# Second cross-attention: the scaling of the probabilities divided between VectorE and GpSimd

### Which function is being tuned?

```python
qh = (q @ Wq).reshape(B, N, NUM_HEADS, HEAD_DIM).transpose(0, 2, 1, 3)
...
scores = jnp.einsum('bhnd,bhmd->bhnm', qh, kh) * scale
attn = jax.nn.softmax(scores, axis=-1)
out = jnp.einsum('bhnm,bhmd->bhnd', attn, vh)
out = out.transpose(0, 2, 1, 3).reshape(B, N, INNER)
return out @ Wo + bo
```

### What was edited?

GpSimd multiplies heads 12 to 15 by the reciprocals of their sums, in its own turn between the reciprocal root of the first norm and the second pair of gathers. It first waits for the reciprocals of that tile (`s_rd`) and for the normalised input of the tile two further on (`s_cn`). VectorE multiplies heads 0 to 11. TensorE's transposes wait for both.

```diff
+        OWN = 3 * H // 4
+        s_rest = sem("probs_rest")
...
                     t = j - 1
                     if 0 <= t < NT:
                         cnorm.pool(pool, t, t % 2)
+                    t = j - 3
+                    if 0 <= t < NT:
+                        pool.wait_ge(s_rd, t + 1)
+                        if t + 2 < NT:
+                            pool.wait_ge(s_cn, t + 3)
+                        nc.gpsimd.tensor_tensor(ex[:, t % 2, OWN:, :], ex[:, t % 2, OWN:, :],
+                                                rden[:, t % 2, OWN:].unsqueeze(2).broadcast_to([P, H - OWN, S]), ALU.mult)\
+                            .then_inc(s_rest, 1)
                     t = j
                     if t < NT:
                         gather(t, K // 2, K)
...
                         pe.wait_ge(s_nrm, t + 1)
+                        pe.wait_ge(s_rest, t + 1)
                         pe.wait_ge(s_ev, 2 * t)
...
                         dve.wait_ge(s_rd, t + 1)
-                        nc.vector.tensor_tensor(ex[:, r % 2, :, :], ex[:, r % 2, :, :],
-                                                rden[:, r % 2, :].unsqueeze(2).broadcast_to([P, H, S]), ALU.mult).then_inc(s_nrm, 1)
+                        nc.vector.tensor_tensor(ex[:, r % 2, :OWN, :], ex[:, r % 2, :OWN, :],
+                                                rden[:, r % 2, :OWN].unsqueeze(2).broadcast_to([P, OWN, S]), ALU.mult).then_inc(s_nrm, 1)
```

### What did one profiled run look like?

How to read it: one execution, slowest core, us unless ns; L and a number is a source line. 1 busy time by engine, 2 the same in 40 slices (tenths; PEclk the granted TensorE clock), 3 DMA queues, 4 the chain that set the end, 5 groups by cost and what they waited for, 6 DMA issues and landing times. The chain is left out here.

```text
span 1157.0 us, 15636 instructions
## 1 busy us (share of the span) xinstructions
PE 951.9 (82%) x4821; PEld 606.5 (52%) x4821; DVE 553.7 (48%) x1400; ACT 430.8 (37%) x990; POOL 515.7 (45%) x681
## 2 busy tenths in 40 slices
PE   2466888887669996989999993899995399999996
PEld 1223344343346774767777771566664156666664
DVE  5344455555347774932222223899983422222221
ACT  2114455554415543855555551222230222222221
POOL 0414354442325553003984434566630346666663
PEclk9859899998879997969999997999997599999999
DMA  5326233331100002214444444433312622222221
GB/s 164 99 79 209 62 86 85 82 85 34 42 1 19 20 20 92 78 32 133 139 139 137 139 131 153 134 118 95 98 51 100 239 37 44 45 42 44 46 44 13
DMA packets 60783, 98.62 MB, mean 85 GB/s; under 512 B 12960, under 2 KB 49632, under 8 KB 60064
## 3 DMA queue, kind: packets, MB, share of 16 engines
q1 hardware_dynamic: 44960, 69.00, 19.1%
q0 software_dynamic: 15600, 28.23, 10.8%
q10 hardware_dynamic: 144, 0.39, 0.1%
HBM read 68.09 MB, written 30.21 MB: 85 GB/s over the span
## 5 line engine op out<-in xcount | busy, mean ns | idle before, releaser
L1914 DVE COPY el_hT<-el_h 128x128 f32<-128x128 f32 (+1 forms) x134 | 54.7, 408 | 300.4 <-PE el_h L1862 300.4
L1740 POOL DMA_INDIRECT el_xg<-rows_l,FROM x118 | 113.9, 965 | 147.0 <-PE el_x L1844 123.6
L1831 PE MATMUL el_gu<-gate_up_sb_l,el_xT 128*128 x312 | 142.0, 598 | 1.8 <-ACT el_xT L1886 1.8
L579 ACT ACTIVATE sa_pT<-sa_ps_unit 128x512 f32<-128x512 f32 (+1 forms) x176 | 92.2, 559 | 106.8 <-PE sa_ps_unit L462 106.3
L1880 ACT ACTIVATE el_sil<-el_gu 128x128 f32<-128x128 f32 (+1 forms) x134 | 49.6, 370 | 219.4 <-PE el_gu L1831 219.4
L1831 PE MATMUL el_gu<-shared_weights,el_xT 128*128 x380 | 109.7, 412 | 3.3 <-ACT el_xT L1886 1.5
L330 POOL TENSOR_SCALAR_AFFINE_SELECT sa_pT<-sa_pT 128x256 f32<-128x256 f32 (+1 forms) x96 | 45.5, 482 | 131.7 <-ACT sa_pT L579 131.7
L637 DVE CUSTOM_DVE_ANT_0 sa_masked<-sa_ps_s,sa_mask 128x384 bf16<-128x384 f32 (+1 forms) x128 | 75.1, 620 | 40.5 <-PE sa_ps_s L447 40.4
L462 PE MATMUL sa_ps_unit<-sa_stack 99*128 99x512 bf16 (+3 forms) x256 | 65.3, 312 | 34.8 <-DMA sa_stack<-sa_mrow 34.4
L1831 PEld LDWEIGHTS el_gu<-gate_up_sb_l,el_xT 128*128 128x128 f32 x312 | 56.8, 192 | 59.5 <-issue 59.5
L1831 PEld LDWEIGHTS el_gu<-shared_weights,el_xT 128*128 128x128 f32 x380 | 66.0, 193 | 40.8 <-issue 35.5
(11 more groups left out here) (237 smaller groups left out, 1854.9 us busy)
## 6 DMA issues: line engine op xcount, KB each, us to landing
sorted_y_l<-el_yg SPq DMA_DIRECT2D x95, 128.0 KB
split_keys<-sa_parts SPq DMA_DIRECT2D x16, 384.0 KB, 2.5
sa_stack<-split_keys SPq DMA_DIRECT2D x32, 192.0 KB
shared_weights<-gate_up_l SPq DMA_DIRECT2D x1, 4352.0 KB, 13.3
sa_stack<-split_keys SPq DMA_DIRECT2D x32, 128.0 KB
rows_l<-x_xn SPq DMA_DIRECT2D x32, 128.0 KB, 1.7
shared_weights<-down_l SPq DMA_DIRECT2D x8, 512.0 KB, 4.1
down_sb_l<-down_l SPq DMA_DIRECT2D x1, 2176.0 KB, 8.2
```

The lines of the kernel that those rows point to most:

```text
L579: nc.scalar.activation(pT[j][:, lo:hi, :], unit[n % 3][:, :(hi - lo) * w].rearrange("p (h t) -> p h t", h=hi - lo), ACT.Exp).then_inc(s_ex, 1)
L1740: nc.gpsimd.indirect_dma_start(xg[:, t % R, :], None, g.rows[m.name], bass.IndirectOffsetOnAxis(ap=g.FROM[:, t - first:t - first + 1], axi ...
L1831: last = nc.tensor.matmul(gu_ps[r % 2][:, n:n + w], xT[:, r % 2, c, :], gate_up[:, e_mid, c, n:n + w], start=c == 0, stop=c == CC - 1)
L1914: nc.vector.tensor_copy(hT[:, r % 2, :, :].rearrange("p c n -> p (c n)"), h_ps[:, :I]).then_inc(s_he, 1)
```

### How long did it take before?

| What | Value |
|---|---|
| Time, median of 3 runs | 1152.71 us (1150.26 to 1158.35) |
| Profiled execution, time / span | 1158.83 us / 1157.0 us |
| Busy in the span: PE, DVE, ACT, POOL | 82%, 48%, 37%, 45% |
| Busy in 735 to 855 us, PE | 111.22 of 120 us |
| Busy in 735 to 855 us, DVE | 113.46 of 120 us |
| Busy in 735 to 855 us, ACT | 32.54 of 120 us |
| Busy in 735 to 855 us, POOL | 73.08 of 120 us |
| Granted TensorE clock in 735 to 855 us | 1.00 |

### Did it help?

The edit cost 0.57% of the run time.

The changed kernel takes 1163.0 us (median of 9 runs, 1159.01 to 1167.31) against 1155.79 us of the kernel before in 9 runs (1150.26 to 1161.55). The ratio is 1.0057, with a 95% interval of 1.0037 to 1.0078: slower by some 0.6%, which is 6.6 us by the ratio and 7.2 us by the medians.

A forecast was written before the change was run, and what follows sets the result against it. VectorE was taken to set the pace; of at most 0.31 us a tile saved, a later GpSimd root left 0.1 to 0.2, or 2 us over the stage. The forecast was 1151 us, with a range of 1146 to 1159.

The forecast's parts named there:

- What bounds the stage: Second cross-attention's steady stretch: VectorE sets the pace, busy 113.46 of 120 us, with TensorE close behind.
- What VectorE saves: VectorE's scaling without four of sixteen heads: at most 0.31 us a tile, 4.9 us over 16 tiles.
- How far GpSimd is shifted: GpSimd's gather behind the new piece: begins near 790.05 instead of 788.38, some 1.65 us later.
- When the reciprocal root is ready: GpSimd's root moves from 792.18 to 793.85, VectorE needs it at 793.76; 0.1 to 0.2 of 0.31 us is left.
- The forecast gain of some 2 us: Whole second cross-attention stage: some 0.1 to 0.2 us left a tile, 2 us over the stage.
- The transposes: TensorE's transposes start some 0.4 us later than 789.54, which fits inside the 1.02 us of idle time behind them.
- The rival that was named: Gathers issued 1.65 us later land too late for VectorE's combining: half a microsecond lost in 14 turns, 1160 us; no separate chance.

### Why was the prediction wrong?

**What bounds the stage.** The prediction said that VectorE sets the pace there. That was right for the kernel before: it waited for no engine between 745 and 845 us. After the change VectorE waits 6.5 us in the same stretch, all of it for the reciprocal root of the second layer norm. GpSimd computes that root in two operations, a small add (128x1) and a power.

**What VectorE saves.** At most 0.31 us a tile were forecast. The scaling of twelve heads takes a median of 0.98 us (0.96 in two other runs, where the add ran ahead of it) instead of 1.22, so 0.24 to 0.27 us. This was near.

**How far GpSimd is shifted.** The forecast was that the new piece, which GpSimd runs between two pairs of gathers, moves the gather behind it by 1.65 us. Before, that gather began 0.27 us ahead of VectorE's first normalisation in the turn; after, 1.33 us behind its start: 1.60 us. The piece itself took 0.61 us, with 0.74 forecast. The shift was right.

**When the reciprocal root is ready: the step that failed.** The prediction moved the root by the same 1.65 us, to end about as late as VectorE needs it, and left 0.1 to 0.2 us a tile as gain. It carried GpSimd's operations over with their old lengths. In the trace, the root ends 2.36 us later by the same count (5.89 us behind the start of the first normalisation instead of 3.53), because the 128x1 add that is its first half took 0.92 us instead of 0.19. The shift had put it behind the start of VectorE's scaling, and it was held until that scaling ended.

**The main cause, outright.** The kernel takes 1163.0 us instead of 1155.79 because that small add on GpSimd now falls beside VectorE's scaling of the probabilities, which reads two tensors in SBUF. It is held until the scaling ends, 0.92 us instead of 0.19, and VectorE then waits 0.65 us a turn for the root.

With the change left as it is and only VectorE's reciprocals moved to PSUM, so that its scaling has one input in SBUF (at the price of a second reciprocal), the add took 0.196 us, the wait went, and the kernel took 0.9976 of the time before (0.9959 to 0.9993), instead of 1.0057. The difference is 0.81%, or about 9.4 us of 1155.99, and the second reciprocal, 0.14 us a turn, is already paid in it. With VectorE scaling all sixteen heads and GpSimd's piece running for nothing, the scaling and the add both grew by 0.27 us and the ratio was 1.0091: the add ends when VectorE's operation ends.

The page "SBUF — State Buffer" of the Trainium skill, in its section "Who interferes with whom", says that a VectorE instruction with two inputs in SBUF contends with a GpSimd instruction that reads SBUF, since its second input comes through the read interface that the two engines share. The trace agrees: the add took 0.92 us beside a scaling from SBUF and 0.196 us beside the same scaling with one input in PSUM.

**What is luck in the sum.** The forecast gain of some 2 us lies near the 2.8 us that the kernel gained with the reciprocals in PSUM. That is no proof of the sum: there the scaling saves 0.27 us a turn and a second reciprocal takes 0.14 us back, whereas the forecast saved up to 0.31 us and lost part of it to a late root. The forecast also counted from 1152.71 us, the median of three runs, and nine runs of the same kernel gave 1155.79. So of the 12.0 us between the forecast of 1151 and 1163.0, some 3.1 lie in the base, 1.7 are the gain that did not come, and 7.2 are the loss.

**The transposes.** They were to be later by 0.4 us and to fit into TensorE's idle time. They did: the score matmuls behind them still waited 0.63 us for ScalarE in the changed kernel, where they had waited 1.02 us.

**The rival that was named.** It gave 1160 us, 7.3 us over the base, by gathers that land too late for VectorE. The loss measured, 7.2 us, is as large by chance, for it did not come that way: in the ten turns between 745 and 845 us VectorE never waited for a gather.

### What carries over to other kernels?

When work is moved to GpSimd, look not only at how long the piece takes but at what the shift puts beside which VectorE operation: here a 0.19 us add slid under a 0.98 us multiplication and became 0.92 us, on the path to the next step. Price each neighbour pair by what VectorE does in it. A multiplication of two tensors in SBUF held GpSimd's add; with one of the two in PSUM, as the reciprocals here, the engines ran side by side. Only one tensor in SBUF is no safe sign, as the normalisations below show. And search for such holds by comparing the mean length of the same instruction in both profiles, since they count as busy time and not as waits.

### What did the runs show of the hardware?

The hold works both ways. With GpSimd's wait for the normalised input left out, GpSimd's piece started 0.13 us ahead of VectorE's first normalisation, and the normalisation took 0.63 us instead of 0.40, ending 0.16 us behind the piece. With the second norm's root put ahead of GpSimd's dense add, that add was under way when VectorE's second normalisation began, which took 0.74 us and ended 0.14 us behind it. These normalisations read one tensor of 256 columns in SBUF and two scalars per partition, not two tensors. The section "Who interferes with whom" of the Trainium skill's page "SBUF — State Buffer" says that the order of issue decides who is blocked, and these two agree.

Two other operations of VectorE were not lengthened. The sum of the probabilities, with one input in SBUF, took 1.22 us with GpSimd's dense add (0.74 us) wholly beside it, in the run with that wait left out. The subtraction of the maxima, which reads the scores from PSUM, took 1.22 us beside GpSimd's piece in the changed kernel.

GpSimd's issue of a gather was longer as well in some places. In the run with the wait left out, one gather of each turn started inside VectorE's scaling and took 1.60 us, against a median of 0.98 us in the changed kernel. In the run with the root ahead of the dense add, two gathers of each turn started inside VectorE's combining of the gathered rows, which also reads two tensors in SBUF, and took 1.26 and 1.19 us. Not every such start was held: in the changed kernel the last gather of each turn began among the same combining operations and took 0.95 us. Which access of the gather was held was not tried.
